# First feed-forward layer of a routed block: weights as the stationary operand, copied per use to a fixed place

**Trace summary.** The page is one execution under the profiler, slowest core; times in us unless marked ns, Lnnn a source line. Parts: engine busy times, 40 slices in busy tenths (PEclk is TensorE's granted clock), DMA queues, the critical chain, the costliest instruction groups (busy, mean ns, idle before and its releaser), DMA issues.

```text
span 415.3 us, 8751 instructions
## 1 busy us (share of the span) xinstructions
PE 359.1 (86%) x3060; PEld 274.5 (66%) x3060; DVE 204.4 (49%) x559; ACT 196.9 (47%) x398; POOL 159.0 (38%) x219
## 2 busy tenths in 40 slices
PE   2775997969959949959959788799999999999996
PEld 2542775746737737737737556488887888888885
DVE  4237566585684694684685944234323222312221
ACT  3423664554735635645637555634445334433431
POOL 4746766474572573673665866200000000000000
PEclk9957898997987987988989988999999999999999
DMA  7876458374453446453354423011010101101000
GB/s 184 242 200 168 145 140 204 110 184 123 125 159 105 129 157 154 117 177 83 102 159 124 139 54 102 12 35 35 24 33 2 35 2 34 36 2 35 2 11 13
DMA packets 32921, 40.40 MB, mean 97 GB/s; under 512 B 9992, under 2 KB 26688, under 8 KB 32880
## 3 DMA queue, kind: packets, MB, share of 16 engines
q1 hardware_dynamic: 26176, 22.07, 20.7%
q0 software_dynamic: 4784, 16.98, 13.4%
q10 hardware_dynamic: 1920, 0.79, 0.8%
HBM read 33.09 MB, written 6.74 MB: 96 GB/s over the span
## 4 chain that ended last, share of the span: by engine, by line
PE 73%; DVE 16%; DMA 3%; ACT 2%; issue 2%; POOL 1%; SPq 1%; ACTq 0%; DVEq 0%
PE bank L1181 15%; PE bank L1153 15%; PE bank L957 5%; PE bank L967 5%; PE bank L1009 5%; PE bank L1163 4%; PE bank L1017 4%; PE bank L991 4%; DVE parts L756 4%; PE bank L977 4%; PE bank L971 4%; DVE bank L745 3%; PE bank L1074 3%; DVE parts L759 2%; PE bank L1034 2%
## 5 line engine op out<-in xcount | busy, mean ns | idle before, releaser
L745 DVE CUSTOM_DVE_ANT_0 bank<-bank,maskb 112x375 f32<-112x375 f32 x128 | 67.8, 568 | 36.5 <-PE bank L957 35.5
L909 DVE SCALAR_TENSOR_TENSOR stage<-bank,wbc,stage 128x448 f16<-128x448 f32 x48 | 32.7, 683 | 85.7 <-ACT stage L708 85.7
L1153 PE MATMUL bank<-wa,ctxT 128*112 x288 | 70.0, 379 | 1.8 <-issue 1.8
L957 PE MATMUL bank<-kst,qbd 128*112 128x375 f16 x128 | 39.6, 373 | 34.5 <-DVE negmax L745 31.0
L1181 PE MATMUL bank<-wb,stage 128*112 x576 | 67.0, 273 | 1.2 <-DVE stage L909 1.2
L527 ACT ACTIVATE pT<-bank 125x448 f32<-125x448 f32 x96 | 49.6, 541 | 37.3 <-PE bank L977 37.3
L1181 PEld LDWEIGHTS bank<-wb,stage 128*112 128x112 f16 x576 | 63.4, 130 | 4.2 <-issue 1.4
L708 ACT ACTIVATE stage<-bank,wbc 128x448 f16<-128x448 f32 x48 | 30.2, 631 | 54.3 <-PE bank L1163 54.2
L445 POOL TENSOR_TENSOR wa<-stage,wa 128x512 f16<-128x512 f32 x32 | 36.7, 1158 | 38.8 <-ACT wa L626 38.6
L445 POOL TENSOR_TENSOR wb<-stage,wb 128x512 f16<-128x512 f32 x32 | 36.7, 1158 | 35.7 <-ACT wb L626 35.6
L1153 PEld LDWEIGHTS bank<-wa,ctxT 128*112 128x112 f16 x288 | 35.8, 130 | 18.8 <-issue 2.1
(11 more groups left out here) (115 smaller groups left out, 473.3 us busy)
## 6 DMA issues: line engine op xcount, KB each, us to landing
stage<-in_L_ffn_Wa POOLq DMA_DIRECT2D x16, 512.0 KB, 5.0
stage<-in_L_ffn_Wb POOLq DMA_DIRECT2D x16, 512.0 KB, 4.6
kst<-k_scr SPq DMA_DIRECT2D x64, 93.8 KB, 2.8
k_scr<-k_hl SPq DMA_DIRECT2D x16, 187.5 KB
ctx_s<-in_ctx SPq DMA_DIRECT2D x8, 336.0 KB
qbd<-q_scr SPq DMA_DIRECT2D x32, 56.0 KB, 2.8
xa<-in_x SPq DMA_DIRECT2D x8, 112.0 KB, 2.3
q_scr<-q_hl SPq DMA_DIRECT2D x32, 28.0 KB
```

The costliest lines, as they stand in the source:

```text
L745: v.tensor_tensor_reduce(out=bank[0:SQ, e, 0:SK], in0=bank[0:SQ, e, 0:SK], in1=maskb[:, b % 2, 0:SK], scale=-1.0, scalar=3.0e38, op0=ALU.a ...
L957: T.matmul(bank[0:SQ, e, 0:SK], qbd[:, b % 2, e, p, :], kst[:, b % 2, p * SK:(p + 1) * SK], start=True, stop=True).then_inc(s["pe_s1"], 1)
L1153: ins = T.matmul(o, x2b[:, b % 2, xs * DT * SQ + t * SQ:xs * DT * SQ + (t + 1) * SQ], wa[:, bass.ds(e * (4 * CHUNK) + ws * (2 * CHUNK) + t ...
```

**Timings so far.**

| what | value |
|---|---|
| time, median of 3 runs | 413.31 us (412.05 to 414.65) |
| profiled execution: its own time, its span | 417.09 us, 415.3 us |
| granted TensorE clock over the span | 0.93 |
| TensorE matmul busy | 359.1 us (86%) |
| VectorE busy | 204.4 us (49%) |
| ScalarE busy | 196.9 us (47%) |
| window 0 to 285 us: TensorE busy, granted clock | 233.00 us, 0.90 |
| window 340 to 360 us: TensorE, VectorE, ScalarE busy, granted clock | 20.00, 4.82, 7.06 us, 1.00 |

**Computes.**

```python
def _L0_ffn_ref(x, W1, b1, W2, b2, Wa, Wb):      # x: 8 x 112 x 256 after attention and layernorm
    ...
    pooled = x.mean(axis=1)
    h = jnp.tanh(pooled @ W1 + b1)
    logits = h @ W2 + b2
    probs = jax.nn.softmax(logits, axis=-1)
    top_p, top_i = jax.lax.top_k(probs, TOP_K)   # TOP_K = 3 of N_ZONES = 8
    top_w = top_p / top_p.sum(axis=-1, keepdims=True)
    onehot = jax.nn.one_hot(top_i, N_ZONES, dtype=x.dtype)
    w = jnp.einsum('bk,bke->be', top_w, onehot)
    zone_outputs = jnp.zeros_like(x)
    for e in range(N_ZONES):
        z = jax.nn.gelu(x @ Wa[e]) @ Wb[e]       # 256 -> 1024 -> 256
        zone_outputs = zone_outputs + z * w[:, e, None, None]
    return x + zone_outputs

x = x + jnp.tanh(g_xattn[0]) * _L0_xattn_ref(_layernorm(x), ctx_1024, ctx_1024, mask, ...)   # 16 heads of 16, 375 keys
x = x + jnp.tanh(g_ffn[0]) * _L0_ffn_ref(_layernorm(x), ...)
```

**Change tried.** The first layer takes a 128x128 block of the zone's weights as the stationary operand and moves the 112 tokens, so that the hidden values come out with the hidden index on the partitions, as the second layer wants them; the transposes and their semaphore go. Each use has 8 hidden blocks x 2 contraction blocks x 3 products = 48 matmuls. Because the zone's number is only known at run time, VectorE copies the zone's first-layer weights (4 x 1024 f16 columns on 128 partitions, in an instruction of 3072 and one of 1024 columns) to two fixed places that are free by then; there is one such copy, not two. ScalarE applies gelu to a 448-column half and right behind it writes the scaled high part; VectorE writes the low part from `h_w` in SBUF. `hT` is double-buffered now, and the first layer's results alternate between banks 0, 1 and 2, 3. VectorE writes an entry's output one use later in its order.

```diff
-        h_f = kst_flat[0:SQ, 0:2 * FF].bitcast(F32)
+        h_w = kst_flat[:, 0:2 * FT * SQ].bitcast(F32)
+        wst3 = wqkvo[:, 0:3, :, :].rearrange("p n t d -> p (n t d)").bitcast(F16)
+        wst1 = qbd[:, 0, :, :, :].rearrange("p e j f -> p (e j f)")[:, 0:CHUNK]
...
-        hT = stage[:].rearrange("p a f -> p (a f)")[:, 0:FT * SQ].bitcast(F16)
+        hT = stage[:].rearrange("p a f -> p (a f)")[:, 0:2 * FT * SQ].bitcast(F16).rearrange("p (a f) -> p a f", a=2)
 
...
-            def gelu(u, hf):
-
-                act.wait_ge(s["g1_done"], u * 2 + hf + 1)
-                need(act, s["ht_full"], u * 2 - 1 + hf)
-                a.activation(h_f[:, hf * 512:(hf + 1) * 512], bank[0:SQ, hf, :], ACT.Gelu_apprx_tanh,
-                             scale=1.0 / WSCALE).then_inc(s["gelu_done"], 1)
-
-            def ht_hi(u, hf):
-                if hf == 0:
-                    act.wait_ge(s["wbc_done"], 1 if u // TOPK < ROUTES[1][0] else 2)
-                act.wait_ge(s["ht_full"], u * 2 + hf + 1)
-                need(act, s["g2_done"], u)
-                a.activation(hT[:, hf * 448:hf * 448 + 448], bank[:, 2 + hf, 0:448], ACT.Copy,
-                             scale=wbc[:, u:u + 1]).then_inc(s["hthi_done"], 1)
+            def hidden(u):
+
+                act.wait_ge(s["wbc_done"], 1 if u // TOPK < ROUTES[1][0] else 2)
+                need(act, s["g2_done"], u - 1)
+                for hf in range(2):
+                    act.wait_ge(s["g1_done"], 2 * u + hf + 1)
+                    need(act, s["htlo_done"], 2 * u - 1 + hf)
+                    cols = slice(hf * QUAD, (hf + 1) * QUAD)
+                    a.activation(h_w[:, cols], bank[:, 2 * (u % 2) + hf, 0:QUAD], ACT.Gelu_apprx_tanh, scale=1.0 / WSCALE).then_inc(s["gelu_done"], 1)
+                    act.wait_ge(s["gelu_done"], 2 * u + hf + 1)
+                    a.activation(hT[:, u % 2, cols], h_w[:, cols], ACT.Copy, scale=wbc[:, u:u + 1]).then_inc(s["hthi_done"], 1)
 
             o_copy(B - 1)
             normed2(B - 2)
             act.wait_ge(s["lo_done"], NPART)
-            gelu(0, 0)
-            gelu(0, 1)
+            hidden(0)
             for u in range(B * TOPK):
-                for hf in range(2):
-                    ht_hi(u, hf)
-                    if u + 1 < B * TOPK:
-                        gelu(u + 1, hf)
+                if u + 1 < B * TOPK:
+                    hidden(u + 1)
...
+            def copy_weights(u):
+
+                if u == ROUTES[1][0] * TOPK:
+                    dve.wait_ge(s["idx_loaded"], 32)
+                e = dve.value_load(idx_row[0:1, u:u + 1], min_val=0, max_val=NZ - 1)
+                need(dve, s["g1_done"], 2 * u)
+                v.tensor_copy(wst3, wa[:, bass.ds(e * (4 * CHUNK), 3 * CHUNK)]).then_inc(s["wst_done"], 1)
+                v.tensor_copy(wst1, wa[:, bass.ds(e * (4 * CHUNK) + 3 * CHUNK, CHUNK)]).then_inc(s["wst_done"], 1)
+
+            def low(u):
+                dve.wait_ge(s["wbc_done"], 1 if u // TOPK < ROUTES[1][0] else 2)
+                for hf in range(2):
+                    dve.wait_ge(s["hthi_done"], 2 * u + hf + 1)
+                    cols = slice(hf * QUAD, (hf + 1) * QUAD)
+                    v.scalar_tensor_tensor(out=hT[:, u % 2, (2 + hf) * QUAD:(3 + hf) * QUAD], in0=h_w[:, cols], scalar=wbc[:, u:u + 1],
+                                           in1=hT[:, u % 2, cols], op0=ALU.mult, op1=ALU.subtract).then_inc(s["htlo_done"], 1)
+
+            def put_out(b):
+                dve.wait_ge(s["g2_done"], TOPK * b + TOPK)
+                dve.wait_ge(r_loaded[b % 2], 16 * (b // 2) + 16)
+                need(dve, out_written[b % 2], 16 * (b // 2))
+                v.scalar_tensor_tensor(out=ob[b % 2], in0=bank[0:SQ, 4 + b % 2, 0:D], scalar=tf_w[0:SQ, :], in1=rb[b % 2],
+                                       op0=ALU.mult, op1=ALU.add).then_inc(s["y_done"], 1)
+
+            dve.wait_ge(s["idx_loaded"], 16)
+            dve.wait_ge(s["hi_done"], NPART)
+            dve.wait_ge(s["lo_done"], NPART)
+            full(dve, ("V1", B - 1))
+            dve.wait_ge(s["pe_st"], tile(B - 1, 0, 0))
+            copy_weights(0)
             for u in range(B * TOPK):
                 b, k = u // TOPK, u % TOPK
-                if k == 0:
-                    dve.wait_ge(s["wbc_done"], 1 if b < ROUTES[1][0] else 2)
-                for hf in range(2):
-                    dve.wait_ge(s["hthi_done"], u * 2 + hf + 1)
-                    v.scalar_tensor_tensor(out=hT[:, FT * SQ + hf * 448:FT * SQ + hf * 448 + 448], in0=bank[:, 2 + hf, 0:448],
-                                           scalar=wbc[:, u:u + 1], in1=hT[:, hf * 448:hf * 448 + 448],
-                                           op0=ALU.mult, op1=ALU.subtract).then_inc(s["htlo_done"], 1)
+                if u + 1 < B * TOPK:
+                    copy_weights(u + 1)
+                low(u)
...
-                if k == TOPK - 1:
-                    dve.wait_ge(s["g2_done"], u + 1)
-                    dve.wait_ge(r_loaded[b % 2], 16 * (b // 2) + 16)
-                    need(dve, out_written[b % 2], 16 * (b // 2))
-                    v.scalar_tensor_tensor(out=ob[b % 2], in0=bank[0:SQ, 4 + b % 2, 0:D], scalar=tf_w[0:SQ, :], in1=rb[b % 2],
-                                           op0=ALU.mult, op1=ALU.add).then_inc(s["y_done"], 1)
+                if k == 0 and b > 0:
+                    put_out(b - 1)
+            put_out(B - 1)
 
...
+            def first(ws, t, f):
+                i = ws * DT + t
+                return wst3[:, i * CHUNK + f * 128:i * CHUNK + f * 128 + 128] if i < 3 else wst1[:, f * 128:f * 128 + 128]
+
+            def g1(u):
 
                 b, k = u // TOPK, u % TOPK
-                if k == 0 and hf == 0:
+                if k == 0:
                     pe.wait_ge(x2b_loaded[b % 2], 16 * (b // 2) + 16)
-                need(pe, s["gelu_done"], u * 2 - 1 + hf)
-                o = bank[0:SQ, hf, :]
-                n = 0
-                for t in range(DT):
-                    for xs, ws in ((0, 0), (0, 1), (1, 0)):
-                        ins = T.matmul(o, x2b[:, b % 2, xs * DT * SQ + t * SQ:xs * DT * SQ + (t + 1) * SQ],
-                                       wa[:, bass.ds(e * (4 * CHUNK) + ws * (2 * CHUNK) + t * CHUNK + hf * 512, 512)],
-                                       start=(n == 0), stop=(n == 3 * DT - 1))
-                        n += 1
-                ins.then_inc(s["g1_done"], 1)
-
-            def ht(u, hf):
-                pe.wait_ge(s["gelu_done"], u * 2 + hf + 1)
-                need(pe, s["htlo_done"], u * 2 - 1 + hf)
-                for f in range(4):
-                    ins = T.transpose(bank[:, 2 + hf, f * SQ:(f + 1) * SQ], h_f[:, hf * 512 + f * 128:hf * 512 + (f + 1) * 128],
-                                      ident[0:SQ, 0:SQ])
-                ins.then_inc(s["ht_full"], 1)
+                if u < 2:
+                    pe.wait_ge(s["dve_max"] if u == 0 else s["act_exp"], s1_no(B, 0, 0) if u == 0 else tile(B, 0, 0))
+                need(pe, s["gelu_done"], 2 * u - 2)
+                pe.wait_ge(s["wst_done"], 2 * u + 2)
+                for f in range(FT):
+                    o = bank[:, 2 * (u % 2) + f // 4, f % 4 * SQ:f % 4 * SQ + SQ]
+                    for t in range(DT):
+                        for xs, ws in ((0, 0), (1, 0), (0, 1)):
+                            ins = T.matmul(o, first(ws, t, f), x2b[:, b % 2, (xs * DT + t) * SQ:(xs * DT + t + 1) * SQ],
+                                           start=(t == 0 and xs == 0 and ws == 0), stop=(t == DT - 1 and ws == 1))
+                    if f % 4 == 3:
+                        ins.then_inc(s["g1_done"], 1)
 
...
             e = zone(0)
-            g1(0, e, 0)
-            g1(0, e, 1)
+            g1(0)
             for u in range(B * TOPK):
                 nxt = None
                 if u + 1 < B * TOPK:
                     if (u + 1) // TOPK >= ROUTES[1][0]:
                         pe.wait_ge(s["idx_loaded"], 32)
                     nxt = zone(u + 1)
-                ht(u, 0)
                 if nxt is not None:
-                    g1(u + 1, nxt, 0)
-                ht(u, 1)
-                if nxt is not None:
-                    g1(u + 1, nxt, 1)
+                    g1(u + 1)
...
```

More of the change, by code:

```diff
@@ L243, in flamingo_layer @@
                  "h_act lg_done nmx_done e_done idx_done wdiag_done wbc_done idx_loaded "
-                 "g1_done gelu_done ht_full hthi_done htlo_done g2_done y_done r_loaded0 r_loaded1 x2b_loaded0 x2b_loaded1 out_written0 out_written1").split()
+                 "wst_done g1_done gelu_done hthi_done htlo_done g2_done y_done r_loaded0 r_loaded1 x2b_loaded0 x2b_loaded1 out_written0 out_written1").split()
         s = {n: sem(n) for n in names}
@@ L1141, in zone @@
                 return pe.value_load(idx_row[0:1, u:u + 1], min_val=0, max_val=NZ - 1)
-            def g1(u, e, hf):
+            def first(ws, t, f):
+                i = ws * DT + t
```

(25 more changed lines are left out.)

**Forecast.** The prediction took TensorE, busy back to back at full granted clock, to bound the feed-forward stage. 23 uses x 1.0 us, plus 1 at the end, minus 6 of losses, gave about 18 us saved: 395 us, range 387 to 405.

**After the run.** Faster: a run takes 4.4% less time than it did.

The changed kernel takes 396.94 us (median of 4, 391.78 to 400.0) against 413.46 us before (median of 4, 412.05 to 414.65): 16.5 us saved. The ratio, 0.956 with a 95% interval of 0.9463 to 0.9657, leaves out the run of 400.0 us, which counts as slow because it is more than 1.5% above the fastest. The forecast was 395.

What follows compares the result with a forecast made beforehand.

Steps and rivals of the forecast that it cites:

- The step on the matmuls' price: First layer of each use: 48 matmuls at 0.049 us, loads hidden, take 2.35 us; a use 4.97 instead of 5.98 us.
- The step on the copy: Between two first layers: the single-buffered weight copy, 1.8 us plus about 0.5 us of handoffs, fits in 2.62 us.
- The forecast time of a copy: VectorE's copy of a use's weights: 2048 words at the pace of a 1792-word memset (1.55 us), so 1.8 us.
- The 0.5 us for handoffs: Around each weight copy, between TensorE and VectorE: about 0.5 us added to the copy's own time.
- The prediction's strongest way to a slower kernel: Weight copy at 1.04 ns a column: 4.3 us plus 0.5, a use 7.15 us, kernel near 440 us; chance of slower 0.11.
- The losses: Feed-forward stage's start and the tail of the last two batches: about 1 us and 5 us, 6 us together.
- At the start 1 us was forecast: Start of the feed-forward stage: the first two copies have no second layer to hide behind, about 1 us net lost.
- 5 us in three waits: Interleaved tail of the last two batches: copies queue behind VectorE work waiting for ScalarE, three stalls, 5 us together.
- The gain at the end: End of the feed-forward stage: about 1 us gained.

**Why the prediction was right, and where two of its terms were off.**

The kernel ended at 396.9 us; 395 was forecast, with a range of 387 to 405.

**The main cause.** TensorE sets the pace of the 24 uses, and its work per use shrank from 5.98 to 4.98 us. Two parts of that are told apart. The transposes are the larger: with 2 of 8 left and nothing else changed, the kernel before fell from 414.3 to 401.7 us and its use from 5.98 to 5.41 us, 0.095 us a transpose, so all eight are worth 0.76 us. The other 0.24 us are the form of the matmuls, as the traces' paces show; no run changed the form alone. Twelve matmuls of 512 columns took 2.60 us of a use before and 48 of 112 take 2.36 now: 5376 columns in place of 6144, while the weight loads, four times as many, stay hidden. In both forms a matmul with its load takes about 3 ns more than its columns at 2.4 GHz (217 ns for 213, 49.2 for 46.7). Over 24 uses, by these numbers, 18 us come from the transposes and 6 from the form, and the copies then take some of it back.

**The step on the matmuls' price was right.** It took 0.049 us for a matmul with its load from four of the same shape in the attention stage (0.20 us for the four, so 0.050 rounded) and forecast 4.97 us a use; 4.98 was measured. The Trainium skill, page "TensorE: Matmul & The Clock Gate", section "Wait — 56ns, not 53.3ns?", gives N / 2.4 GHz plus about 2.5 ns from the start of one back-to-back matmul to the next. For 112 columns that is an estimate of 49.2 ns. The trace agrees, here with a weight load of its own for each matmul: 2.36 / 48 = 0.0492 us.

**The step on the copy was right in what mattered.** It said that the copy of a use's weights has to fit between two first layers, in the 2.62 us of a second layer, and would. Without copies a steady use took 4.98 us, the same; with every copy made twice it took 5.43 us, and TensorE waited 22 times in the 24 uses. The forecast time of a copy, 1.8 us by the pace of a memset, was too long: it took 1.30 us from start to end. The 0.5 us for handoffs were about right: a copy starts 0.31 us after the second layer does (352.11 - 351.80), and where TensorE waits for one, as for the first, it goes on 0.15 us after the copy's end (256.87 - 256.72). The memset was a poor measure of a copy, and the step held because either number fits.

The prediction's strongest way to a slower kernel was a copy at 1.04 ns a column, and 440 us in the end. It did not come about: the copy took 0.27 ns a column. The 1.04 ns were read from operations with two tensor inputs, one of them float32, and where that input lies is not the reason, as the same operation took 683 ns with it in PSUM and 680 ns with it in SBUF. The Trainium skill, page "VectorE: DVE Perf Modes", section "Side-by-side: where the cycles go for N=2048 bf16", puts an operation with one source, 16-bit values and both ends in SBUF at four elements a cycle, which makes an estimate of 0.26 ns an element at the page's 0.96 GHz. The trace agrees, with the 0.27 ns between the two sizes of copy.

**The losses: two terms were mis-sized, in opposite directions.** At the start 1 us was forecast, because the first two copies have no second layer to hide behind. From the copy of the shares to the first second layer it is 8.23 us before (269.99 - 261.76) and 11.27 after (265.16 - 253.89), a loss of 3.0 us. The stage meant below runs from that copy to the last output. Most of what was missed is the clock: TensorE idled 3.72 us for the first copy, its granted clock stood at 0.50, and the first first layer took 4.0 us in place of 2.36. With that idle time filled by throw-away matmuls the clock was 1.00 and the stage 1.5 us shorter. The Trainium skill, page "TensorE: Matmul & The Clock Gate", section "Part 1: The HAM clock gate", has these two levels, 1.2 and 2.4 GHz, and an idle engine at the lower. The trace agrees, with 0.50 after that wait and 1.00 in the steady uses.

In the uses that share TensorE with the remaining work of the last two entries, 5 us in three waits were forecast. The three waits came where they were expected, behind VectorE's work that waits for ScalarE or TensorE, and were 0.93, 1.04 and 1.38 us, 3.35 together. A copy 0.5 us shorter than assumed, three times, is about the difference; no run tested that alone. So the losses were 6.4 us where 6 were forecast, and that the sum came out is partly luck: one error made up for the other.

**The gain at the end was right.** About 1 us was forecast. The last two second layers now run back to back, 48 matmuls in 5.41 us, so the last one starts 2.6 us after the one before it. It was 409.56 - 404.82 = 4.74 us, of which 1 us is the gain of every use; 1.1 us is the gain of the end.

Put together: 23 uses at 1.0 us, plus 1.1, minus 3.0 and 3.35, is 17.8 us, and the stage got 17.4 us shorter.

**What the copies cost in all.** Without them the kernel takes 389.9 us, 7.1 less, and the stage 9.0 less: 5.1 us at the start, the rest in the uses with the remaining work of the last two entries. That bounds what is left to gain by handing over the weights better. No run tried how; a first copy issued earlier, a second place for the weights or a copy ahead of the remaining work would be the next things to try.

What stays open: one cannot read the gain off two single profiled executions, whose spans differ by 25 us; the stage differs by 17.4 and the medians by 16.5. The attention stage ahead of it, the same in all six kernels, took between 253.9 and 261.9 us in the six profiled executions. In the shortest (the changed kernel) TensorE was busy for 205.1 us at a granted clock of 0.91, in the kernel before for 211.6 us at 0.89, with 1982 matmuls in each. So most of that difference is in how long TensorE's work took; why the clock differs is open.

**What to carry to other kernels.**

When TensorE is busy back to back, choose the operand roles so that the result comes out in the layout the next matmul wants: a transpose costs its full time (0.095 us each here), while four times as many weight loads cost nothing here, each behind 112 moving columns. If that makes a run-time choice of weights need a copy, work out the window between the last reader and the next, 2.62 us here, and compare it with the copy and its handoffs (1.30 us and about 0.5 us): below it, the copy is free; above it, every use pays the difference. Take the price of the copy from a copy of the same type and place, not from another operation. Then look at the places without a window, the start and stretches where the copying engine has other waits ahead of the copy, and allow for a low clock behind a long wait.

**What was not expected of the hardware.**

A wait of TensorE can cost more than its length. After idling 3.72 us the first layer ran at a granted clock of 0.50 and lost 1.6 us more. With every copy made twice, first layers after waits of 5.40, 2.92, 2.27 and 2.34 us had a mean granted clock of 0.60 to 0.65 and lasted 3.5 to 3.8 us each in place of 2.36, but the one after 2.72 us ran at 1.00, as did those after 1.59, 0.93, 1.04 and 1.38 us in the changed kernel.

The copy of f16 from SBUF to SBUF took 0.966 us for 3072 columns and 0.420 us for 1024: 0.27 ns a column and 0.15 us fixed, 1.30 us from the start of the first to the end of the second, below the 1.8 us that the pace of a memset had suggested for both.
